# Packing 24 adjacency rows per code, four successive rows to a partition, in a graph-attention kernel on one core

## The chip, the cores and the metric

One Trainium2 chip, one of its cores. The metric is the device time of one execution in microseconds; the median of three runs stands for a kernel. The profile is one more execution, recorded by the hardware profiler.

## The reference

One graph-attention layer over 8192 nodes with 128 features, 4 heads of 32, after a layer norm and a relu, with the input added at the end. `adj` is an 8192 x 8192 float32 matrix of zeros and ones, 268 MB: each source node (a row) has an edge to a target node (a column) with probability 0.000488, and each node has one to itself, so that a target has about five sources.

```python
h = jnp.maximum(_layernorm(x, axis=-1), 0.0)
h_prime = (h @ weight.T).reshape(n, heads, f_out)
alpha_src = jnp.sum(h_prime * att_src, axis=-1)
alpha_dst = jnp.sum(h_prime * att_dst, axis=-1)
C = alpha_src[None, :, :] + alpha_dst[:, None, :]
adj_t = adj_matrix.T[..., None]
tau = adj_t * jnp.exp(jnp.maximum(0.2 * C, C))
att_weights = tau / jnp.sum(tau, axis=1, keepdims=True)
z = jnp.einsum('mnh,nhf->mhf', adj_t * att_weights, h_prime)
out = x + z.reshape(n, heads * f_out) + bias
```

## The kernel before, in words

The kernel reads the whole of `adj` once, finds the few ones in it, and computes only with them.

**Setup.** The first stage normalises x, projects it, and writes a table `node_table` in HBM with a row of 132 numbers for each node (4 logits and 128 projected features). GpSimd writes it in 16 groups of 512 rows (L410).

**Reading and packing.** The 8192 targets are 64 tiles of 128, in 8 bands of 8 tiles. A band is read in 16 chunks of 2 MB: 512 rows by 1024 columns. SyncE issues them (`load`, L358, one DMA per chunk) into a ring of 4 buffers. Before it issues chunk n it waits that TensorE has packed chunk n-4, and that chunk n-2 has landed (`IN_FLIGHT = 2`), so at most two are on their way. Partition p of a buffer holds row p of each of the chunk's four blocks of 128 rows. `pack_chunk` (L473) does 32 matmuls per chunk: a 128 x 128 tile of adjacency is the stationary operand, and the moving one is `pack_w`, 8 columns of powers of two, which turns 16 successive rows into one number, a *code* whose bits say which of the 16 sources have an edge. ScalarE copies the codes to SBUF (`keep_codes`, L633, L645). A target then has 512 codes, nearly all zero.

**The last band** is read in narrower pieces, so that its first targets are complete earlier (`LAST = (4, 2, 1, 1)`, `last_chunks`, L377): 8 chunks of 4 tiles' width, 4 of 2, and twice 2 of one tile's width, each 2 MB all the same, with rows of 2048, 1024 and 512 bytes. They are called chunks 0 to 15 of the last band. TensorE packs chunks 0 to 11 of it during the four pairs of the band before (three for each), and chunks 12 to 15 during the first pair of the last band.

**Searching.** VectorE works in 32 *pairs* of target tiles, numbered 0 to 31, four to a band. For each tile `find_codes` (L840 to L855) runs five searches over all codes of a target: the 8 largest, where they are, their removal, the next 8, and where those are. `decode` then takes up to three bits out of each code by its exponent, turns them into source numbers (code index times 16 plus the bit's position), and takes the 16 largest of 48. Then `list_edges` (L941, L944), `spread` on TensorE (L506), `pick_sources` (L958 to L974), one indirect DMA for each block of 128 edges on GpSimd (`gather`, L421, 12 for a pair), the logits and the weighting (L984 to L1000), the sums on TensorE (`sum_edges`, L521), and `finish`. All this is a pipeline by pairs: in the slot of pair q, VectorE searches for pair q, picks sources for pair q-1, weights for q-2 and finishes q-3, in an order written out by hand.

`pick_sources` of pair q waits for `edges_kept`, so for `spread` of pair q on TensorE and its copy on ScalarE (L671). TensorE runs `spread` of pair 28, the first of the last band, behind the packing of chunk 15. If a target has too many edges for the lists, a flag starts a dense computation, which these inputs do not need.

Of the kernel before, what the change touches and what calls it, by code (L numbers as in the profile page):

```python
# [30 lines left out]
PACK = 16  # L31
GPT = P // PACK
# [26 lines left out]

class Pair(NamedTuple):  # L60
# [7 lines left out]
def const_layout(n_codes):  # L68

    widths = [("before", P), ("slot", SLOTS), ("edge_of", BLOCKS), ("pack", GPT)]  # L70
    at, cols = 0, {}
    for name, w in widths:
        cols[name] = (at, at + w)
        at += w
    return cols, at


def gat_kernel(nc, x, adj, weight, att_src, att_dst, bias, eye, consts, edges, masks, out, force_dense=False):
# [7 lines left out]
    CODES = N // PACK  # L86
# [4 lines left out]
    BAND = 32  # L91
    BANDS = T // WIDE
    BP = WIDE // PAIR
    CT = BAND // WIDE
    CHUNKS = T // CT
    PER_PAIR = CHUNKS // BP
    STAGED = WIDE * CT * GPT
# [13 lines left out]
    assert CODES == 512 and LW * 3 <= 512  # L111

    cols, n_const = const_layout(CODES)
    table = nc.dram_tensor("node_table", (N, ROW), F32, kind="Internal").ap()

    with ExitStack() as ctx:
# [10 lines left out]
        ring = sb("ring", [P, RING, BAND * P])  # L127
# [6 lines left out]
        pack_w = sb("pack_w", [P, GPT], BF16)  # L134
# [51 lines left out]
        ones = of_target[:, 0, 0:P]  # L186
        gathered_all = gathered[:, :, :, :].rearrange("p u n c -> p (u n) c")
# [38 lines left out]
        def edge_view(ap):  # L226
# [9 lines left out]
            "normed turned relued projected rows_kept halves_kept rows_free biased "  # L236
# [60 lines left out]
        def last_chunks():  # L297

            at = 0
            for wide in LAST:  # L300
                for c in range(T * wide // BAND):
                    yield at, wide, c
                at += wide

# [16 lines left out]
        def _(sp):  # L321
# [51 lines left out]
            for n, (at_tile, wide, c) in enumerate(last_chunks(), (BANDS - 1) * CHUNKS):  # L373
                sp.wait_ge(S["packed"], n - RING + 1)
                landed(n - IN_FLIGHT)
                tiles, at_target = BAND // wide, ((BANDS - 1) * WIDE + at_tile) * P
                sp.dma_start(ring[:, n % RING].rearrange("p (t m) -> p t m", m=wide * P),  # L377
                             adj[c * tiles * P:(c + 1) * tiles * P, at_target:at_target + wide * P]
                             .rearrange("(t p) m -> p t m", p=P)).then_inc(ring_in[n % RING], 16)
            sp.wait_ge(S["z_stored"], 16 * (PAIRS + 1))  # L380
            sp.wait_ge(S["flag_ready"], 1)
            with sp.If(sp.value_load(flag[0:1, 0:1], min_val=0, max_val=P * 5) > 0):
                with sp.Fori(0, T) as m:
                    for c in range(DCHUNKS):
# [4 lines left out]
                        sp.dma_start(d_src[:, c % 2], table[c * DC * P:(c + 1) * DC * P, :]  # L389
                                     .rearrange("(t p) c -> p t c", p=P)).then_inc(S[f"d_src{c % 2}"], 16)  # L390
# [7 lines left out]
        def _(pool):  # L398
            pool.wait_ge(S["consts_in"], 16 * N_CONST_DMAS)
            with pool.Fori(0, GROUPS // ROW_BUFFERS) as i:  # L400
                for w in range(ROW_BUFFERS):
# [8 lines left out]
                    pool.dma_start(table[bass.ds(g * PG * P, PG * P), :].rearrange("(a p) c -> p a c", p=P),  # L410
                                   table_rows[w]).then_inc(rows_in[w], 16)

            for w in range(ROW_BUFFERS):
                pool.wait_ge(rows_in[w], 16 * GROUPS // ROW_BUFFERS)
            def gather(q, u, part=None):
# [4 lines left out]
                for b in range(own.start, own.stop):  # L420
                    pool.indirect_dma_start(gathered[:, u, b, 0:ROW], None, table[:, :],  # L421
                                            bass.IndirectOffsetOnAxis(src_idx[:, u, b:b + 1], 0),
                                            bounds_check=N - 1, oob_is_err=False
# [11 lines left out]
        def _(pe):  # L435
# [48 lines left out]
            def pack_last(first, last):  # L484

                for n, (_, wide, _) in enumerate(last_chunks(), (BANDS - 1) * CHUNKS):
                    if first <= n - (BANDS - 1) * CHUNKS < last:
                        pe.wait_ge(S["codes_kept"], n - STAGES + 1)
                        pe.wait_ge(ring_in[n % RING], 16 * (n // RING + 1))
                        pack_chunk(n % RING, n % STAGES, wide)  # L490
# [129 lines left out]
        def _(act):  # L620
# [7 lines left out]
            def keep_codes(band, buffer, c):  # L628
# [4 lines left out]
                nc.scalar.copy(codes[:, buffer, :, c * CT * GPT:(c + 1) * CT * GPT],  # L633
# [3 lines left out]
            def keep_last_codes(first, last):  # L637

                for n, (at_tile, wide, c) in enumerate(last_chunks(), (BANDS - 1) * CHUNKS):
                    if first <= n - (BANDS - 1) * CHUNKS < last:  # L640
                        if n == (BANDS - 1) * CHUNKS:
                            act.wait_ge(S["codes_free"], (BANDS - 2) * BP)
                        act.wait_ge(S["packed"], n + 1)
                        at_code, count = c * (BAND // wide) * GPT, BAND // wide * GPT
                        nc.scalar.copy(codes[:, (BANDS - 1) % 2, at_tile:at_tile + wide, at_code:at_code + count],  # L645
                                       ps_codes[:, n % STAGES, 0:STAGED].rearrange("p (b n) -> p b n", b=wide)
                                       ).then_inc(S["codes_kept"], 1)
# [12 lines left out]
            for c in range(GROUPS - 2, CHUNKS):  # L660
                keep_codes(0, 0, c)
            act.wait_ge(S["biased"], GROUPS)
# [73 lines left out]
        def _(dve):  # L736
# [42 lines left out]
            v.tensor_copy(pack_w[:, :], pack_f).then_inc(S["pack_ready"], 1)  # L779
# [45 lines left out]
            def find_codes(at, part=None):  # L825
# [3 lines left out]
                if at.band == BANDS - 1 if isinstance(at.band, int) else False:  # L829
                    tiles = at.pair * PAIR + (PAIR if part is None else part + 1)  # L830
                    dve.wait_ge(S["codes_kept"], (BANDS - 1) * CHUNKS + tiles * T // BAND)
# [263 lines left out]
            with dve.If(dve.value_load(flag[0:1, 0:1], min_val=0, max_val=P * 5) > 0):  # L1095
                with dve.Fori(0, T) as m:
# [7 lines left out]
                    for c in range(DCHUNKS):  # L1104
                        k = m * DCHUNKS + c
                        dve.wait_ge(S[f"d_adj{c % 2}"], m * (8 * DCHUNKS) + 16 * (c // 2 + 1))
                        dve.wait_ge(S[f"d_src{c % 2}"], m * (8 * DCHUNKS) + 16 * (c // 2 + 1))
# [52 lines left out]
```

## Time and profile before

| | us |
|---|---|
| median of 3 runs | 912.21 |
| lowest and highest | 911.34, 914.24 |
| the profiled execution | 907.84 |
| its span | 906.2 |

| engine | busy us | share of the span |
|---|---|---|
| TensorE matmul | 479.6 | 53% |
| VectorE | 655.7 | 72% |
| ScalarE | 129.6 | 14% |
| GpSimd | 474.6 | 52% |

The DMA queue of SyncE moved 273.31 MB in 95856 packets and took 80.6% of what the 16 DMA engines have in the span. A busy share is a mean over stages that have different limits. The kernel has two: up to about 809 us the ring is loaded, and after that the last pairs are worked off. The profile is read by stage: the digits in 40 slices show where the DMA engines stop being busy, and the chain of waits shows what each stage ends on.

### The profile page before, as it was taken

How to read it: one execution, taken by the hardware profiler on the slowest of the kernel's cores; microseconds unless marked ns; L12 is line 12 of the kernel's file. 1: busy time of each engine (PE TensorE's matmuls, PEld its weight loads, DVE VectorE, ACT ScalarE, POOL GpSimd, SP SyncE). 2: the span in 40 equal slices, each digit the busy share in tenths (PEclk: the TensorE clock that was granted, in tenths of full speed). 3: DMA queues.
4: the chain of work that ended last, by engine and by line, in shares of the span. 5: the costliest groups of instructions: out<-in, count | busy, mean ns of one | idle time of the engine just before them, and what ended most of it. 6: DMA issues, size and time to landing. Idle time of an engine off the chain costs nothing.

```text
span 906.2 us, 17736 instructions
## 1 busy us (share of the span) xinstructions
PE 479.6 (53%) x5897; PEld 455.0 (50%) x5897; DVE 655.7 (72%) x2282; ACT 129.6 (14%) x278; POOL 474.6 (52%) x420
## 2 busy tenths in 40 slices
PE   0555524564556656666666456656555545543344
PEld 0454414464556656655556455645555445543344
DVE  5622168686887688768885888678776888878883
ACT  1222101111111111111111111111111111101100
POOL 0343302754665466665555466536654666555574
PEclk9977555676775575556666677657777777768767
DMA  8999999999999999999999999999999999851111
GB/s 238 410 398 400 392 405 405 392 398 398 393 388 389 394 383 393 386 368 382 389 380 384 392 395 390 382 366 381 386 382 372 372 350 303 217 139 38 41 44 36
DMA packets 118230, 304.71 MB, mean 336 GB/s; under 512 B 10471, under 2 KB 44295, under 8 KB 118144
## 3 DMA queue, kind: packets, MB, share of 16 engines
q1 hardware_dynamic: 95856, 273.31, 80.6%
q0 software_dynamic: 13568, 26.08, 9.1%
q10 hardware_dynamic: 8720, 4.20, 1.6%
q8 instruction: 51, 0.84, 0.4%
q14 instruction: 35, 0.29, 0.1%
HBM read 299.25 MB, written 8.52 MB: 340 GB/s over the span
## 4 chain that ended last, share of the span: by engine, by line
DMA 77%; DVE 7%; issue 7%; POOL 5%; SPq 2%; PE 1%; ACT 0%; POOLq 0%; DVEq 0%; ACTq 0%
DMA ring<-in_adj 75%; POOL gathered L421 5%; DMA gathered<-node_table,src_idx 2%; SPq L328 1%; DVE of_target L944 1%; DVE codes_left L846 1%; DVE top_at L844 1%; PE ps_edge L506 1%; DVE top_at L855 1%; DVE top_code L840 0%; DVE top_code L851 0%; SPq L358 0%; DVE of_target L941 0%; SPq L330 0%; PE ps_edge L521 0%
## 5 line engine op out<-in xcount | busy, mean ns | idle before, releaser
L421 POOL DMA_INDIRECT gathered<-node_table,src_idx x384 | 441.5, 1150 | 342.0 <-DVE src_idx L974 195.1
L521 PE MATMUL ps_sum<-gathered,edge_rows 128*128 128x132 f32 x744 | 161.2, 408 | 131.8 <-DVE gathered L1000 131.8
L521 PEld LDWEIGHTS ps_sum<-gathered,edge_rows 128*128 128x128 f32 x744 | 154.1, 313 | 134.8 <-DVE gathered L1000 134.8
L473 PE MATMUL ps_codes<-pack_w,ring 128*128 128x8 bf16 x4096 | 124.1, 167 | 136.3 <-DMA ring<-in_adj 134.2
L473 PEld LDWEIGHTS ps_codes<-pack_w,ring 128*128 128x128 bf16 x4096 | 123.1, 101 | 145.0 <-issue 116.7
L506 PE MATMUL ps_edge<-lists,of_target 128*128 128x149 f32 x768 | 155.0, 369 | 37.9 <-ACT edge_rows L671 34.5
L506 PEld LDWEIGHTS ps_edge<-lists,of_target 128*128 128x128 f32 x768 | 138.5, 249 | 46.5 <-issue 43.0
L633 ACT COPY codes<-ps_codes 128x256 f32<-128x256 f32 x112 | 42.0, 375 | 363.7 <-PE ps_codes L473 354.0
L671 ACT COPY edge_rows<-ps_edge 128x894 f32<-128x894 f32 x64 | 57.9, 905 | 173.9 <-PE ps_edge L506 173.9
L840 DVE MAX8 top_code<-codes 128x8 f32<-128x512 f32 x64 | 41.3, 686 | 48.2 <-ACT codes L633 44.1
L944 DVE SCALAR_TENSOR_TENSOR of_target<-edge_no_sb,edge_end,of_target 128x768 f32<-128x768 uint16 x64 | 65.2, 1018 | 2.3
L1000 DVE TENSOR_TENSOR gathered<-gathered 128x1536 f32<-128x1536 f32 (+1 forms) x33 | 56.5, 1711 | 1.1
L497 PE MATMUL ps_misc<-degree,const_sb 128*128 128x2 f32 (+1 forms) x66 | 15.7, 307 | 74.5 <-DVE degree L916 74.5
L497 PEld LDWEIGHTS ps_misc<-degree,const_sb 128*128 128x128 f32 x66 | 13.2, 249 | 76.9 <-DVE degree L916 76.9
L851 DVE MAX8 top_code<-codes_left 128x8 f32<-128x512 f32 x64 | 41.3, 686 | 4.9 <-DVE codes_left L846 2.6
L855 DVE FIND_INDEX8 top_at<-top_code,codes_left 128x8 uint32<-128x512 f32 x64 | 43.1, 685 | 0.0
L844 DVE FIND_INDEX8 top_at<-top_code,codes 128x8 uint32<-128x512 f32 x64 | 43.1, 684 | 0.0
L846 DVE MATCH_REPLACE8 codes_left<-top_code,codes 128x512 f32<-128x512 f32 x64 | 42.8, 675 | 0.0
L941 DVE TENSOR_SCALAR of_target<-edge_no_sb,lists 128x768 f32<-128x768 uint16 x64 | 39.6, 618 | 1.1
L406 POOL TENSOR_TENSOR x_all<-x_all,edge_rows 128x512 f32 x16 | 20.5, 1280 | 28.7 <-DVE of_target L798 28.3
L265 DVE COPY gathered<-ps_edge 128x264 f32<-128x264 f32 x12 | 5.2, 433 | 36.4 <-PE ps_edge L462 36.4
L996 DVE TENSOR_TENSOR gathered<-tau,most_tau 128x48 f32<-128x48 f32 (+1 forms) x33 | 7.0, 211 | 33.3 <-ACT tau L677 33.3
(115 smaller groups left out, 464.8 us busy)
## 6 DMA issues: line engine op xcount, KB each, us to landing
ring<-in_adj SPq DMA_DIRECT2D x128, 2048.0 KB, 11.3
gathered<-node_table,src_idx POOLq DMA_INDIRECT x384, 2.6
out<-z_out ACTq DMA_DIRECT2D x31, 128.0 KB, 7.7
node_table<-gathered POOLq DMA_DIRECT2D x12, 264.0 KB, 7.1
node_table<-codes_left POOLq DMA_DIRECT2D x2, 264.0 KB, 6.8
node_table<-edge_rows POOLq DMA_DIRECT2D x2, 264.0 KB, 7.3
lists<-in_eye SPq DMA_DIRECT2D x4, 64.0 KB, 3.5
edge_no_sb<-in_edges SPq DMA_DIRECT2D x1, 192.0 KB, 4.4
```

Source lines behind the costliest of these rows:

```text
L421: pool.indirect_dma_start(gathered[:, u, b, 0:ROW], None, table[:, :], bass.IndirectOffsetOnAxis(src_idx[:, u, b:b + 1], 0), bounds_check= ...
L473: last = pe.matmul(ps_codes[:, stage, at_code:at_code + GPT], halves[:, t, b, :, 1], pack_w[:, :], start=True, stop=True)
L506: last = pe.matmul(ps_edge[:, e // 3, (e % 3) * LW:(e % 3 + 1) * LW], of_target[:, b, e * P:(e + 1) * P], lists[:, u, b, :], start=True, s ...
L521: last = pe.matmul(sums[:, b * VAL:(b + 1) * VAL], edge_rows[:, u, block, C_HOT:LW], gathered[:, u, block, HEADS:], start=(e == 0), stop=( ...
L633: nc.scalar.copy(codes[:, buffer, :, c * CT * GPT:(c + 1) * CT * GPT], ps_codes[:, c % STAGES, 0:STAGED].rearrange("p (b n) -> p b n", b=WIDE)
L671: nc.scalar.copy(edge_rows[:, u, b * BLOCKS:(b + 1) * BLOCKS, :].rearrange("p (k b) c -> p k b c", k=2), edge_view(ps_edge)).then_inc(S["e ...
L840: st.mark(v.max(first[b], codes_of[b]))
L844: st.mark(v.max_index(top_at[:, b, 0:TOP], first[b], codes_of[b]))
L846: last = v.match_replace(codes_left[:, b, :], first[b], codes_of[b], 0.0)
L855: st.mark(v.max_index(top_at[:, b, TOP:SLOTS], second[b], codes_left[:, b, :]))
L944: v.scalar_tensor_tensor(of_target[:, b, :], edge_no, edge_end[:, b:b + 1], of_target[:, b, :], ALU.is_lt, ALU.mult).then_inc(S["of_target ...
L1000: v.tensor_tensor(rows, rows, weight_of.unsqueeze(3).to_broadcast([P, count, HEADS, FO]), ALU.mult).then_inc(S["weighted"], 1)
```

## The change

A code now holds 24 sources in place of 16. A chunk of the wide bands has the same 512 rows as before, but partition p of the buffer now holds the four *successive* rows 4p to 4p+3 (`"(p t) m -> p t m"`). Six partitions, so 24 rows, make one code; there are 22 codes for 512 rows (the last is partly filled), and 16 x 22 = 352 for a target. The four 128 x 128 tiles of a chunk's target tile are now accumulated into one group of 22 numbers, each with its own 22 columns of `pack_w`. There are still 32 matmuls for a chunk, with 22 columns in place of 8.

The source number that `decode` computes is code index times 24 plus the bit. That runs over 16 x 528 numbers with gaps of 16 at each block's end, and `node_table` gets rows for the gaps, which GpSimd fills with zeros at the start. In the last band one DMA can no longer bring a chunk, since its rows belong to 2, 4 or 8 blocks of 512: `load` of a chunk becomes 2, 4 or 8 DMAs of 1 MB, 512 KB or 256 KB. The waits stay by chunk.

```diff
-PACK = 16
-GPT = P // PACK
+PACK = 24
+ROWS = 4
+LANES = PACK // ROWS
+CPC = -(-P // LANES)
+BLOCK = ROWS * P
+TABLE_BLOCK = CPC * PACK
...
-    CODES = N // PACK
+    CODES = N // BLOCK * CPC
...
-    table = nc.dram_tensor("node_table", (N, ROW), F32, kind="Internal").ap()
+    table = nc.dram_tensor("node_table", (BLOCKS_IN * TABLE_BLOCK, ROW), F32, kind="Internal").ap()
...
-        ring = sb("ring", [P, RING, BAND * P])
+        ring = sb("ring", [P, RING, ROWS * WIDE * P])
...
                 sp.dma_start(ring[:, k].rearrange("p (t m) -> p t m", m=WIDE * P),
-                             adj[c * CT * P:(c + 1) * CT * P, targets].rearrange("(t p) m -> p t m", p=P)
+                             adj[c * BLOCK:(c + 1) * BLOCK, targets].rearrange("(p t) m -> p t m", p=P)
                              ).then_inc(ring_in[k], 16)
...
-            for n, (at_tile, wide, c) in enumerate(last_chunks(), (BANDS - 1) * CHUNKS):
+            for n, at_tile, wide, block, blocks, _ in last_band:
                 sp.wait_ge(S["packed"], n - RING + 1)
-                landed(n - IN_FLIGHT)
-                tiles, at_target = BAND // wide, ((BANDS - 1) * WIDE + at_tile) * P
-                sp.dma_start(ring[:, n % RING].rearrange("p (t m) -> p t m", m=wide * P),
-                             adj[c * tiles * P:(c + 1) * tiles * P, at_target:at_target + wide * P]
-                             .rearrange("(t p) m -> p t m", p=P)).then_inc(ring_in[n % RING], 16)
+                behind = n - IN_FLIGHT - (BANDS - 1) * CHUNKS
+                if behind < 0:
+                    landed(n - IN_FLIGHT)
+                else:
+                    sp.wait_ge(ring_in[(n - IN_FLIGHT) % RING], last_band[behind].landed)
+                at_target = ((BANDS - 1) * WIDE + at_tile) * P
+                rows_of = ring[:, n % RING].rearrange("p (s t m) -> p s t m", s=blocks, t=ROWS)
+                for s in range(blocks):
+                    sp.dma_start(rows_of[:, s], adj[(block + s) * BLOCK:(block + s + 1) * BLOCK, at_target:at_target + wide * P]
+                                 .rearrange("(p t) m -> p t m", p=P)).then_inc(ring_in[n % RING], 16)
...
+            nc.gpsimd.memset(gap_rows, 0.0).then_inc(S["gap_zeroed"], 1)
+            pool.wait_ge(S["gap_zeroed"], 1)
+            pool.dma_start(table.rearrange("(c r) w -> c (r w)", r=TABLE_BLOCK)[:, BLOCK * ROW:TABLE_BLOCK * ROW],
+                           gap_rows).then_inc(S["gap_in"], 16)
...
-                halves = ring[:, k].bitcast(BF16).rearrange("p (t b m e) -> p t b m e", b=wide, m=P, e=2)
-                tiles = BAND // wide
-                for b in range(wide):
-                    for t in range(tiles):
-                        at_code = (b * tiles + t) * GPT
-                        last = pe.matmul(ps_codes[:, stage, at_code:at_code + GPT], halves[:, t, b, :, 1],
-                                         pack_w[:, :], start=True, stop=True)
+                blocks = WIDE // wide
+                halves = ring[:, k].bitcast(BF16).rearrange("p (s t b m e) -> p s t b m e", s=blocks, b=wide, m=P, e=2)
+                for s in range(blocks):
+                    for b in range(wide):
+                        at_code = (b * blocks + s) * CPC
+                        for t in range(ROWS):
+                            last = pe.matmul(ps_codes[:, stage, at_code:at_code + CPC], halves[:, s, t, b, :, 1],
+                                             pack_w[:, t, :], start=(t == 0), stop=(t == ROWS - 1))
...
-                nc.scalar.copy(codes[:, buffer, :, c * CT * GPT:(c + 1) * CT * GPT],
+                nc.scalar.copy(codes[:, buffer, :, c * CPC:(c + 1) * CPC],
...
-    consts[:, slice(*cols["pack"])] = (p[:, None] // PACK == np.arange(GPT)) * 2.0 ** (p[:, None] % PACK)
+    for t in range(ROWS):
+        at_pack = cols["pack"][0] + t * CPC
+        consts[:, at_pack:at_pack + CPC] = (p[:, None] // LANES == np.arange(CPC)) * 2.0 ** (p[:, None] % LANES * ROWS + t)
```

Two places in the order of instructions. The first is SyncE's queue in the last band, where the narrower chunks are issued; `128x32x128` is 128 partitions by 32 rows by 128 columns. Before, from chunk 10 on:

```order
L377 DMA ring<-in_adj 128x16x256 [waits ring_in0,packed]
L377 DMA ring<-in_adj 128x16x256 [waits ring_in1,packed]
L377 DMA ring<-in_adj 128x32x128 [waits ring_in2,packed]
L377 DMA ring<-in_adj 128x32x128 [waits ring_in3,packed]
L377 DMA ring<-in_adj 128x32x128 [waits ring_in0,packed]
```

And now, from chunk 11 on:

```order
L405 DMA ring<-in_adj 128x4x256 [waits ring_in1,packed]
L405 DMA ring<-in_adj 128x4x256 x3
L405 DMA ring<-in_adj 128x4x128 [waits ring_in2,packed]
L405 DMA ring<-in_adj 128x4x128 x7
L405 DMA ring<-in_adj 128x4x128 [waits ring_in3,packed]
```

A chunk of one tile's width is eight DMAs where it was one, and the first of the eight has the waits. Over the band there are 64 in place of 16.

The second place is TensorE in the middle bands, around the sums and the spreading of a pair. Before:

```order
L521 MATMUL ps_sum<-gathered,edge_rows 128x132 [waits z_scaled,weighted]
L521 MATMUL ps_sum<-gathered,edge_rows 128x132 x11
L473 MATMUL ps_codes<-pack_w,ring 128x8 [waits ring_in2,codes_kept]
L473 MATMUL ps_codes<-pack_w,ring 128x8 x31
L506 MATMUL ps_edge<-lists,of_target 128x149 [waits edges_kept,of_target_ready]
L506 MATMUL ps_edge<-lists,of_target 128x149 x5
```

And now:

```order
L556 MATMUL ps_sum<-gathered,edge_rows 128x132 [waits z_scaled,weighted]
L556 MATMUL ps_sum<-gathered,edge_rows 128x132 x11
L508 MATMUL ps_codes<-pack_w,ring 128x22 [waits ring_in2,codes_kept]
L508 MATMUL ps_codes<-pack_w,ring 128x22 x31
L541 MATMUL ps_edge<-lists,of_target 128x149 [waits edges_kept,of_target_ready]
L541 MATMUL ps_edge<-lists,of_target 128x149 x5
```

Nothing moved there: the packing keeps its place, its waits and its 32 matmuls, which have 22 columns.

## Rows read from the trace of the kernel before

**Rows 1.** The page, DMA digits and GB/s in 40 slices of 22.7 us.

```profile
DMA  8999999999999999999999999999999999851111
GB/s 238 410 398 400 392 405 405 392 398 398 393 388 389 394 383 393 386 368 382 389 380 384 392 395 390 382 366 381 386 382 372 372 350 303 217 139 38 41 44 36
```

**Rows 2.** The DMA queue's own waits, SyncE: total us, times, longest.

```profile
SPq L358 <- DMA ring<-in_adj: 507.9, 98, 7.3
SPq L345 <- DMA ring<-in_adj: 162.6, 28, 8.4
...
SPq L377 <- PE ps_codes L473: 4.4, 2, 3.9
```

**Rows 3.** The chain that ended last, from 787 us: start us, us, what.

```profile
787.14 21.86 DMA ring<-in_adj
...
809.13 0.99 PE ps_codes L473 x32
810.13 3.20 PE ps_edge L506 x12
813.40 0.91 ACT edge_rows L671
...
814.45 1.77 PE ps_edge L506 x12
816.25 0.91 ACT edge_rows L671
817.18 0.19 DVE place L958
```

**Rows 4.** Timeline of VectorE, pairs 29 and 31: start us, us [idle before].

```profile
810.85 0.18 DVE L921 TENSOR_TENSOR over_bits<-over_bits,rest 128x32 f32<-128x32 f32 x1
817.18 0.18 DVE L958 TENSOR_TENSOR place<-const_sb,edge_rows 128x12 f32<-128x12 f32 x1 [6.15 <-ACT edge_rows L671]
...
858.93 0.21 DVE L984 TENSOR_TENSOR logit<-gathered,edge_rows 128x48 f32<-128x48 f32 x1 [1.88 <-DMA gathered<-node_table,src_idx]
```

**Rows 5.** Groups of VectorE by form: xcount | busy us, mean ns | idle before.

```profile
L855 DVE FIND_INDEX8 top_at<-top_code,codes_left 128x8 uint32<-128x512 f32 x64 | 43.1, 685 | 0.0
...
L846 DVE MATCH_REPLACE8 codes_left<-top_code,codes 128x512 f32<-128x512 f32 x64 | 42.8, 675 | 0.0
...
L840 DVE MAX8 top_code<-codes 128x8 f32<-128x512 f32 x64 | 41.3, 686 | 48.2 <-ACT codes L633 44.1 <-DVE of_target L944 1.9
...
L906 DVE MATCH_REPLACE8 bit_at<-lists,cand 128x48 f32<-128x48 f32 x64 | 11.9, 193 | 0.0
...
L902 DVE MAX8 lists<-cand 128x8 f32<-128x48 f32 x64 | 10.4, 203 | 5.4 <-DVE cand L895 1.2
```

**Rows 6.** Timeline of GpSimd, first and last gathers of pairs 29 to 31.

```profile
840.99 0.99 POOL L421 DMA_INDIRECT gathered<-node_table,src_idx  x1 [4.33 <-DVE src_idx L974]
...
856.78 1.00 POOL L421 DMA_INDIRECT gathered<-node_table,src_idx  x1 [0.31 <-issue]
861.96 2.00 POOL L421 DMA_INDIRECT gathered<-node_table,src_idx  x1 [4.19 <-DVE src_idx L974]
...
877.77 1.00 POOL L421 DMA_INDIRECT gathered<-node_table,src_idx  x1 [0.30 <-issue]
...
894.53 1.00 POOL L421 DMA_INDIRECT gathered<-node_table,src_idx  x1 [0.30 <-issue]
```

**Rows 7.** Windows: engines' busy us (x), granted clock, DMA share, GB/s.

```profile
587.00:681.00 94.00, 52.82 (x700) 50.09 (x699) 74.09 (x254) 13.97 (x28) 53.35 (x47) 0.68 1.00 379
757.00:809.00 52.00, 21.54 (x284) 20.61 (x282) 42.84 (x148) 6.14 (x12) 32.30 (x29) 0.71 0.89 223
```

**Rows 8.** The tile ring: ns min/median/max, and first and last start us.

```profile
L358 SPq DMA_DIRECT2D ring<-in_adj x112: 367/373/508, 19.6 to 675.4; - x112
...
L377 SPq DMA_DIRECT2D ring<-in_adj x16: 367/368/6340, 680.8 to 787.1; - x16
```

**Rows 9.** Timeline of TensorE, sums and spreading of a late pair.

```profile
844.23 4.48 PE L521 MATMUL ps_sum<-gathered,edge_rows 128*128 128x132 f32 x24 [5.55 <-DVE gathered L1000]
848.54 1.68 PE L506 MATMUL ps_edge<-lists,of_target 128*128 128x149 f32 x12
```

**Rows 10.** Timeline of GpSimd, its first instruction of the setup.

```profile
28.91 1.25 POOL L406 TENSOR_TENSOR x_all<-x_all,edge_rows 128x512 f32 x1 [28.32 <-DVE of_target L798]
```

More of the change, by code:

```diff
@@ L57, in wait @@
         engine.wait_ge(self.sem, self.base + (self.n if n is None else n))
+class LastChunk(NamedTuple):
+    n: int
+    at_tile: int
+    wide: int
+    block: int
+    blocks: int
+    landed: int
 class Pair(NamedTuple):
@@ L68, in const_layout @@
 def const_layout(n_codes):
-    widths = [("before", P), ("slot", SLOTS), ("edge_of", BLOCKS), ("pack", GPT)]
+    widths = [("before", P), ("slot", SLOTS), ("edge_of", BLOCKS), ("pack", ROWS * CPC)]
     at, cols = 0, {}
@@ L90, in gat_kernel @@
     STAGES = 4
-    BAND = 32
+    BLOCKS_IN = N // BLOCK
     BANDS = T // WIDE
     BP = WIDE // PAIR
-    CT = BAND // WIDE
-    CHUNKS = T // CT
+    CHUNKS = BLOCKS_IN
     PER_PAIR = CHUNKS // BP
-    STAGED = WIDE * CT * GPT
+    STAGED = WIDE * CPC
     FIRST_BANDS = -(-3 // BP)
@@ L110, in gat_kernel @@
     X_PARTS = 4
-    assert CODES == 512 and LW * 3 <= 512
+    assert CODES == 352 and LW * 3 <= 512 and ROWS == PG
     cols, n_const = const_layout(CODES)
-    table = nc.dram_tensor("node_table", (N, ROW), F32, kind="Internal").ap()
+    table = nc.dram_tensor("node_table", (BLOCKS_IN * TABLE_BLOCK, ROW), F32, kind="Internal").ap()
     with ExitStack() as ctx:
@@ L297, in last_chunks @@
         def last_chunks():
-            at = 0
+            at, counts = 0, [16 * (BANDS - 1) * CHUNKS // RING] * RING
+            n = (BANDS - 1) * CHUNKS
             for wide in LAST:
-                for c in range(T * wide // BAND):
-                    yield at, wide, c
+                blocks = WIDE // wide
+                for block in range(0, BLOCKS_IN, blocks):
+                    counts[n % RING] += 16 * blocks
+                    yield LastChunk(n, at, wide, block, blocks, counts[n % RING])
+                    n += 1
                 at += wide
+        last_band = list(last_chunks())
+        assert len(last_band) == CHUNKS
         def waited(engine):
@@ L388, in _ @@
                                      .rearrange("(t p) m -> p t m", p=P)).then_inc(S[f"d_adj{c % 2}"], 16)
-                        sp.dma_start(d_src[:, c % 2], table[c * DC * P:(c + 1) * DC * P, :]
-                                     .rearrange("(t p) c -> p t c", p=P)).then_inc(S[f"d_src{c % 2}"], 16)
+                        for k in range(DC // ROWS):
+                            at_row = (c * (DC // ROWS) + k) * TABLE_BLOCK
+                            sp.dma_start(d_src[:, c % 2, k * ROWS:(k + 1) * ROWS, :], table[at_row:at_row + BLOCK, :]
+                                         .rearrange("(t p) c -> p t c", p=P)).then_inc(S[f"d_src{c % 2}"], 16)
                     sp.wait_ge(S["d_z_ready"], m + 1)
@@ L484, in pack_last @@
             def pack_last(first, last):
[L486 to L490, printed above, removed]
+                for chunk in last_band[first:last]:
+                    n = chunk.n
+                    pe.wait_ge(S["codes_kept"], n - STAGES + 1)
+                    pe.wait_ge(ring_in[n % RING], chunk.landed)
+                    pack_chunk(n % RING, n % STAGES, chunk.wide)
             def offsets(at, part=None):
@@ L637, in keep_last_codes @@
             def keep_last_codes(first, last):
[L639 to L647, printed above, removed]
+                for n, at_tile, wide, block, blocks, _ in last_band[first:last]:
+                    if n == (BANDS - 1) * CHUNKS:
+                        act.wait_ge(S["codes_free"], (BANDS - 2) * BP)
+                    act.wait_ge(S["packed"], n + 1)
+                    nc.scalar.copy(codes[:, (BANDS - 1) % 2, at_tile:at_tile + wide, block * CPC:(block + blocks) * CPC],
+                                   ps_codes[:, n % STAGES, 0:STAGED].rearrange("p (b n) -> p b n", b=wide)
+                                   ).then_inc(S["codes_kept"], 1)
             for g in range(GROUPS):
@@ L830, in find_codes @@
                     tiles = at.pair * PAIR + (PAIR if part is None else part + 1)
-                    dve.wait_ge(S["codes_kept"], (BANDS - 1) * CHUNKS + tiles * T // BAND)
+                    dve.wait_ge(S["codes_kept"], (BANDS - 1) * CHUNKS + tiles * CHUNKS // WIDE)
                 elif at.pair == 0:
```

18 lines of the change are left out of this document (11 added, 7 removed).

## The prediction

> **What bounds the kernel now.** I read the page's slices first. The DMA digit is 9 from the second slice to the 34th, at 350 to 410 GB/s for nearly all of it, and falls to 1 after the 36th [rows 1]. So the loads of the ring fill the span up to about 809 us, and something else the last 97 us. Next come the waits of SyncE's own queue, which say what holds the next load back: 507.9 + 162.6 us of waiting for a chunk to land, and 4.4 us in two waits for TensorE's packing in the last band [rows 2]. No load waits for VectorE in any amount. The whole length of the ring stage is therefore a matter of how fast the DMA engines move 2 MB chunks, two at a time.
>
> Then the chain of waits from 787 us on. The last load of the ring takes 21.86 us and lands at 809.0; TensorE packs it, and only then spreads pair 28, which stands behind it in its queue; the ScalarE copy ends at 817.2, and `pick_sources` of pair 28 starts at 817.18 [rows 3]. VectorE was done with everything else at 811.0 and stood idle for 6.15 us [rows 4]. So at 817 us VectorE has slack, and the last chunk decides.
>
> After that the chain runs over VectorE once (slot of pair 30) and then over GpSimd: the gathers of pair 29 go from 840.99 to 857.8, VectorE waits 1.88 us for them [rows 4], the gathers of pair 30 start at 861.96, and from there to the last gather at 894.53 GpSimd has no gap beyond its 0.3 us between two of them [rows 6].
>
> **The five searches.** At 512 columns they take 685, 675 and 686 ns. The same operations at 48 columns take 193 (replace) and 203 ns (max) [rows 5]. The slope is (686-203)/464 = 1.041 ns for a column of MAX8 and (675-193)/464 = 1.039 for MATCH_REPLACE8; FIND_INDEX8 has no narrow row and is taken at the same slope. From 512 to 352 columns each search loses 160 x 1.04 = 0.166 us. Five searches make 0.83 us for a tile, 1.66 us for a pair, 53 us for all 64 tiles. That is the large number of this change, and nearly all of it lies beside the loads: until 809 us no load waits for VectorE, so what it gains in pairs 0 to 29 only lengthens its own waits, the 6.15 us of slack among them.
>
> **What is left on the path.** After 817 us the only searches on the chain are those of pair 30: they bring the gathers of pair 29 forward by **1.66 us**. Those of pair 31's first tile (0.83 us) come before the 1.88 us wait for the gathers of pair 29 and make it longer. Those of its second tile come while GpSimd is busy without a gap: its sources have to be there at 877.77, and that end is set by twelve gathers at 1.3 us each, which are as many as before. So the end moves by 1.66 us, not by more.
>
> **Packing.** Still 32 matmuls for a chunk; the last chunk's took 0.99 us, 31 ns each [rows 3]. The new ones have 22 columns and accumulate four to a group. For the 22 columns and the accumulation the nearest rows are the sums, which accumulate (4.48 us for 24, 187 ns), and the spreading, which does not and has more columns (1.68 us for 12, 140 ns) [rows 9]. Their difference of 47 ns for a matmul is the upper end of the cost, 32 x 47 = 1.5 us for a chunk; the lower end is nothing. Over the ring it is hidden: TensorE is busy 52.8 us of 94 [rows 7], and 16 chunks at 1.5 us would add 24 us to such a stretch. On the path stands the last chunk alone. I take 0, since the weights of 128 columns still have to be loaded for each matmul and the moving part is the smaller one, and keep 1.5 us for the range. ScalarE copies 176 numbers where it copied 256, off the path.
>
> **Setup.** The memset of the gap rows and its DMA stand ahead of GpSimd's first instruction, before which it is idle for 28.32 us [rows 10]: hidden. If they took longer than that, ScalarE's first write into the second code buffer would be late. The constants grow by 80 columns, 41 KB, which at 400 GB/s [rows 1] is 0.1 us.
>
> **The loads.** This is where the uncertainty is, since 790 us of the span are theirs: 1% of it is 7.9 us, more than all the rest. Two things change. First, the order of rows: the same 512 rows with the same 4 KB pieces, but partitions lie four rows (128 KB) apart in place of one (32 KB), and the pieces of one partition 32 KB apart in place of 4 MB. No row of the trace shows the one against the other. The engines are at 0.99 to 1.0 of their time in the middle bands [rows 7], so there is little to win there. Second, the last band's 16 DMAs become 64. An issue takes 0.37 us on SyncE, but those of the narrow chunks took up to 6.34 us for one DMA [rows 8], which is to say that SyncE was held while its 4096 pieces went out; eight issues at 0.37 are 3.0 us, inside that. The pieces themselves are the same in number and size, the waits are by chunk as before, and two chunks in flight are up to 16 DMAs. I take 0 for both, because bytes, piece sizes and depth in flight stay; the ends are in the rivals.
>
> **Sum.** -1.66 (pair 30's searches) + 0 (packing) + 0.1 (constants) + 0 (loads) = -1.6 us on an execution of 907.84, which gives 906.2; on the median of 912.21, which is 4.4 us above the profiled execution, it gives **910.6 us**. A measurement of this kernel tells 0.3%, 2.7 us, from no change, so this is "the same".
>
> **Rival 1, slower: each further DMA costs the queue something.** The last band has 48 more, 28 of them in the last 52 us. If each costs its issue time of 0.37 us [rows 8] as a gap in the transfers, the last four chunks land 28 x 0.37 = 10.4 us later. The point from which it decides is zero: pair 28 already waits for the last chunk, so each us is paid in full. For it: this stretch is at 0.89 and not at 1.0 already [rows 7], the engines are not kept fed. Against it: up to 16 are in flight. The time is 910.6 + 10.4 = **921**. The other row order could do the same by another way, at 7.9 us for each 1% over the whole ring. Chance 0.25.
>
> The Trainium skill speaks for this rival. DMA: Bandwidth & Descriptors, section "Rules for kernel authors", asks for 1 MiB or more per DMA, and its section on the anatomy of one DMA gives, for GpSimd's queue, a fixed 2.0 us for each. Estimated by that page, 32 DMAs of 256 KB would take 32 x (2.0 + 0.6) = 83 us if they ran one after the other; the trace so far only shows what large DMAs do here. The same page, in "Latency and other measured facts", has copies slow down when the partitions' rows lie 2 MiB and more apart, but nearly not at 512 KiB; the change goes to 128 KiB, so by it no slowdown is due.
>
> **Rival 2, faster: the loads of the last band get denser.** One DMA of 4096 pieces is handed out in one go, with the DMA share at 0.89 over 52 us; smaller DMAs may feed the 16 engines more evenly, and successive rows may be read better. If the share rose to the 1.0 of the middle bands [rows 7], the stretch would shrink by 52 x 0.11 = 5.7 us. VectorE can follow, since it has its 6.15 us of idle time [rows 4] and gains 1.66 us in each pair before. The time is 910.6 - 5.7 = **904.9**. Against it: pieces of 512 bytes remain. Chance 0.30.
>
> **Rival 3: the searches do not scale with the columns,** or the packing's 1.5 us stands on the path and takes the gain away: **912.2**. The rows at 48 and 512 columns speak against the first. Chance 0.05.
>
> **How the numbers follow.** The forecast, with loads as before, has 0.40, between 908 and 913. With rival 3 it makes most of "same": 0.41 with what the edges take; "faster" is rival 2 and the forecast's own lower edge, 0.34; "slower" is rival 1, 0.25. The range goes from 903, a little below rival 2, to 920, just short of the full price of rival 1, whose smaller sizes are as likely.
>
> **What would show it.** Right: the searches at about 519 ns, VectorE busy some 53 us less in all, its idle time before `pick_sources` of pair 28 grown from 6 us to above 10, the last chunk landed near 809 us, and about 95 us from there to the end. Wrong: the landing moved. Earlier or later by more than 3 us tells for rival 2 or 1, and the place where it parts, before 681 us or after, tells the row order from the splitting. A wait of SyncE for packing of more than a few us would mean that TensorE's accumulation costs more than the 47 ns taken as its bound.

## The result: 1.7% faster, and nearly all of it where the prediction had put nothing

| | before | changed |
|---|---|---|
| median us | 912.35 | 897.05 |
| lowest, highest | 911.34, 914.24 | 895.46, 897.91 |
| profiled execution | 907.84 | 897.91 |
| its span | 906.2 | 896.0 |

The ratio is 0.983, with a 95% interval of 0.981 to 0.985; 910.6 us was forecast, and 903 to 920 was the range. The two profiled spans differ by 10.2 us and the medians by 15.3. The profiled execution of before was 4.4 us below its median, so the sizes below are held against the interval of the ratio, which is 13.7 to 17.7 us.

The page's slices of the changed kernel, to be laid beside [rows 1]:

```profile
DMA  8999999999999999999999999999999999981111
GB/s 233 400 373 390 396 398 400 394 396 396 397 386 389 390 390 385 391 383 372 386 388 384 394 379 385 394 371 378 383 390 386 380 365 346 283 204 38 41 43 38
```

The middle is as before; in the slices 34 to 36 there are 346, 283 and 204 GB/s where there were 303, 217 and 139. The waits of SyncE's queue, as in [rows 2] (L380 and L367 are the wide bands, L401 the last one):

```profile
SPq L380 <- DMA ring<-in_adj: 495.3, 98, 7.4
...
SPq L367 <- DMA ring<-in_adj: 76.3, 14, 9.5
SPq L401 <- DMA ring<-in_adj: 41.6, 11, 6.0
...
SPq L405 <- PE ps_codes L508: 0.2, 1, 0.2
```

The loads are still bound by their own landing. The chain at the end of the ring, beside [rows 3]:

```profile
794.40 6.55 DMA ring<-in_adj
...
801.10 1.00 PE ps_codes L508 x32
802.10 3.19 PE ps_edge L541 x12
...
805.37 0.92 ACT edge_rows L705
...
806.42 1.77 PE ps_edge L541 x12
808.21 0.91 ACT edge_rows L705
809.15 0.19 DVE place L992
```

It is the same chain, 8.0 us earlier: the last chunk lands at 801.0 and not at 809.0. From there to the span's end are 95.0 us, where there were 97.2. So 8.0 of the 10.2 us come from the loads and 2.2 from what follows (1.7 of them before the gathers of pair 29, 0.5 behind the last gather). Within the loads, the first DMA of the last band starts at 683.3 us (680.8 before [rows 8]), so its length fell from 128.2 to 117.7 us. The windows say in which part, beside [rows 7]; columns as there, first the changed kernel:

```profile
683.00:761.00 78.00, 45.71 (x578) 43.84 (x576) 61.79 (x230) 11.29 (x23) 49.57 (x44) 0.74 1.06 367
761.00:801.00 40.00, 19.45 (x236) 18.70 (x236) 33.43 (x120) 3.73 (x9) 26.63 (x23) 0.71 1.07 274
```

The kernel before in the stretch of the same 40 us:

```profile
761.00:801.00 40.00, 18.35 (x233) 17.74 (x230) 31.85 (x112) 4.21 (x10) 23.04 (x20) 0.70 0.88 216
```

The first twelve chunks take 78 us (76.2 before, up to the issue of chunk 12 at 757.0). The last four, one tile wide with pieces of 512 bytes, take 39.7 us from the first issue to the last landing, where they took 52.0: 274 GB/s against 216. The gain of the loads is all there, 12.3 us. Up to the first issue of chunk 12 the profile of the changed kernel is 4.3 us behind the other (761.3 against 757.0), and the landing is earlier by only the difference. Most of that lag looks like the spread between profiles: the first issue of the last band lies between 679.5 and 683.3 us in all profiles of this case with two chunks in flight. This was not tested further. Without it, 12.3 and 2.2 make 14.5 us, inside the interval of the ratio.

VectorE's groups, beside [rows 5]:

```profile
L889 DVE FIND_INDEX8 top_at<-top_code,codes_left 128x8 uint32<-128x352 f32 x64 | 32.4, 519 | 0.0
L880 DVE MATCH_REPLACE8 codes_left<-top_code,codes 128x352 f32<-128x352 f32 x64 | 32.1, 509 | 0.0
...
L874 DVE MAX8 top_code<-codes 128x8 f32<-128x352 f32 x64 | 30.6, 519 | 48.3 <-ACT codes L668 44.2 <-DVE of_target L978 1.6
```

They are 519, 509 and 519 ns; VectorE is busy 601.3 us and not 655.7. Its timeline before `pick_sources` of pair 28, beside [rows 4]:

```profile
803.36 0.18 DVE L955 TENSOR_TENSOR over_bits<-over_bits,rest 128x32 f32<-128x32 f32 x1
809.15 0.18 DVE L992 TENSOR_TENSOR place<-const_sb,edge_rows 128x12 f32<-128x12 f32 x1 [5.61 <-ACT edge_rows L705]
```

VectorE still waits for the last chunk, 5.61 us, though that chunk is 8 us earlier: VectorE is done with everything else at 803.5 and not at 811.0, 7.5 us earlier, by its shorter searches.

### The profile page after: what moved, and what is told of

Same layout as the page of the kernel before. It is cut to its first block, busy times and chain, and to the rows that moved or that the text cites. A ratio compares the mean times of both kernels' runs of the same rounds, so it can differ in the third digit from the quotient of the medians.

```text
span 896.0 us, 17787 instructions
## 1 busy us (share of the span) xinstructions
PE 483.5 (54%) x5897; PEld 458.4 (51%) x5897; DVE 601.3 (67%) x2282; ACT 121.5 (14%) x278; POOL 472.9 (53%) x422
## 4 chain that ended last, share of the span: by engine, by line
DMA 77%; SPq 7%; issue 5%; DVE 4%; POOL 4%; PE 2%; ACT 0%; POOLq 0%; ACTq 0%; DVEq 0%
DMA ring<-in_adj 76%; SPq L405 4%; POOL gathered L455 4%; PE ps_sum L556 1%; SPq L350 1%; DMA gathered<-node_table,src_idx 1%; PE ps_edge L541 1%; DVE gathered L1034 1%; SPq L380 0%; PE ps_codes L508 0%; SPq L352 0%; PE ps_edge L556 0%; DVE of_target L978 0%; DVE codes_left L880 0%; DVE top_at L878 0%
## 5 line engine op out<-in xcount | busy, mean ns | idle before, releaser
L508 PE MATMUL ps_codes<-pack_w,ring 128*128 128x22 bf16 x4096 | 125.4, 176 | 163.0 <-DMA ring<-in_adj 159.7
L668 ACT COPY codes<-ps_codes 128x176 f32<-128x176 f32 x112 | 34.7, 310 | 372.9 <-PE ps_codes L508 347.9
L874 DVE MAX8 top_code<-codes 128x8 f32<-128x352 f32 x64 | 30.6, 519 | 48.3 <-ACT codes L668 44.2
L992 DVE TENSOR_TENSOR place<-const_sb,edge_rows 128x12 f32<-128x12 f32 (+1 forms) x33 | 5.8, 176 | 49.5 <-ACT edge_rows L705 49.5
L439 POOL TENSOR_TENSOR x_all<-x_all,edge_rows 128x512 f32 x16 | 20.5, 1280 | 26.3 <-DVE of_target L832 25.9
L885 DVE MAX8 top_code<-codes_left 128x8 f32<-128x352 f32 x64 | 30.6, 519 | 5.0 <-DVE codes_left L880 2.6
L889 DVE FIND_INDEX8 top_at<-top_code,codes_left 128x8 uint32<-128x352 f32 x64 | 32.4, 519 | 0.0
L878 DVE FIND_INDEX8 top_at<-top_code,codes 128x8 uint32<-128x352 f32 x64 | 32.4, 519 | 0.0
L880 DVE MATCH_REPLACE8 codes_left<-top_code,codes 128x352 f32<-128x352 f32 x64 | 32.1, 509 | 0.0
```

Source lines behind the costliest of these rows:

```text
L508: last = pe.matmul(ps_codes[:, stage, at_code:at_code + CPC], halves[:, s, t, b, :, 1], pack_w[:, t, :], start=(t == 0), stop=(t == ROWS - 1))
L668: nc.scalar.copy(codes[:, buffer, :, c * CPC:(c + 1) * CPC], ps_codes[:, c % STAGES, 0:STAGED].rearrange("p (b n) -> p b n", b=WIDE)).then ...
L878: st.mark(v.max_index(top_at[:, b, 0:TOP], first[b], codes_of[b]))
L889: st.mark(v.max_index(top_at[:, b, TOP:SLOTS], second[b], codes_left[:, b, :]))
```

## The experiments

Ratios are to the kernel before, run on the same chip in turn. Theory S: splitting a chunk into several DMAs feeds the 16 DMA engines better. Theory O: the order of rows does it. Theory V: the shorter searches do.

### One part of the change at a time

**The split alone** (`e1_split_only`), in the kernel before, order of rows as it was:

```diff
-                sp.dma_start(ring[:, n % RING].rearrange("p (t m) -> p t m", m=wide * P),
-                             adj[c * tiles * P:(c + 1) * tiles * P, at_target:at_target + wide * P]
-                             .rearrange("(t p) m -> p t m", p=P)).then_inc(ring_in[n % RING], 16)
+                rows_of = ring[:, n % RING].rearrange("p (t m) -> p t m", m=wide * P)
+                for s in range(tiles // CT):
+                    at_row = (c * tiles + s * CT) * P
+                    sp.dma_start(rows_of[:, s * CT:(s + 1) * CT], adj[at_row:at_row + CT * P, at_target:at_target + wide * P]
+                                 .rearrange("(t p) m -> p t m", p=P)).then_inc(ring_in[n % RING], 16)
```

> The kernel before, with the last band's chunks brought by 2, 4 or 8 DMAs of four blocks of 128 rows each, in the old order of rows; nothing else changed. Theory S (splitting feeds the 16 DMA engines more evenly while the pieces are 512 bytes long, and that is the gain): the last chunk lands 8 to 12 us earlier and the time is 900 to 904 us, ratio 0.987 to 0.991. Theory O (the order of rows is the gain): ratio 1.00, 911 to 913 us. Theory V (VectorE's shorter searches are the gain): ratio 1.00.

Measured: 0.986 (0.984 to 0.989). TensorE's and VectorE's timelines:

```profile
797.74 1.82 PE L484 MATMUL ps_codes<-pack_w,ring 128*128 128x8 bf16 x64
```

```profile
807.53 0.17 DVE L969 TENSOR_TENSOR place<-const_sb,edge_rows 128x12 f32<-128x12 f32 x1
```

The gain is a little more than S expected, 897.9 us and not 900 to 904. The last two chunks are packed in one go, 64 matmuls without a gap: both had landed. VectorE has no wait before `pick_sources`. The split without the shorter searches gives most of the gain; V is out as the main cause.

**The order alone, in the last band** (`e2_last_order`): one DMA per chunk.

```diff
-                             .rearrange("(t p) m -> p t m", p=P)).then_inc(ring_in[n % RING], 16)
+                             .rearrange("(p t) m -> p t m", p=P)).then_inc(ring_in[n % RING], 16)
```

> The kernel before, with one DMA per chunk in the last band as before, but partition p holding successive rows (8, 16 or 32 of them) in the last band alone. The codes of the last band then stand for other rows than the source numbers say, so its output is that of other sources; the amount of work is the same. Theory O: the last four chunks take 40 us in place of 52, ratio 0.987. Theory S: ratio 1.00, 911 to 913 us. Theory V: 1.00.

Measured: 0.988 (0.986 to 0.990), the last packing at 798.7 us. So each of S and O was right about its own edit and wrong about the other: either edit alone gives the gain, and neither is needed for it. Both theories fall as they stood.

**The order alone, in the wide bands** (`e4_order_only`): the same edit in `load`.

> The kernel before, with partition p holding four successive rows in the seven wide bands (the last band as before). The codes then stand for other rows than the source numbers say, so the output is that of other sources; the amount of work is the same. If the order of rows matters in the wide bands, where nine tenths of the ring's time lie, the ratio moves off 1: 0.995 if it accounts for the 4 to 5 us of the medians' difference that the profiles' last band does not show. If not: 1.00, and the ring's first 112 chunks take 661 us as before.

Measured: 0.999 (0.998 to 1.001). The first 112 chunks took from 20.0 to 679.5 us. In the wide bands a partition reads 4 pieces of 4 KB, and it does not matter whether they are 4 MB or 32 KB apart.

**The changed kernel with searches over 512 columns** (`e3_wide_search`):

```diff
-        codes = sb("codes", [P, 2, WIDE, CODES])
+        codes = sb("codes", [P, 2, WIDE, SEARCHED])
...
+            nc.gpsimd.memset(codes[:, :, :, CODES:].rearrange("p a b c -> p (a b) c"), 0.0).then_inc(S["gap_zeroed"], 1)
```

> The changed kernel, with the codes of a target padded by 160 zero columns that are written once in the setup, so that the five searches run over 512 columns again. All else is as changed. Theory S or O, with the searches on the path only in pair 30: the gain stays but for 1.7 to 2.5 us, 899 to 900 us, ratio 0.985 to 0.987. Theory V: the gain goes, ratio 0.997 to 1.00.

Measured: 0.987 (0.984 to 0.989), against 0.983 for the changed kernel. The spans differ by 1.9 us (897.9 and 896.0). The ratios differ by 3.5 us, but their intervals overlap, so the size is not shown by them. The gain as a whole is not V's.

### What the two edits have in common

In the chunks of one tile's width, a partition of the kernel before reads 32 pieces of 512 bytes one after the other that lie 128 rows apart, and a row is 32 KB: a step of exactly 4 MB (4 MiB). "One after the other" is the order of the DMA's access pattern; the trace holds no addresses, so the order on the engines is not shown. Such a row of pieces is called a run below. The split cuts that run to 4 pieces; successive rows make the step 32 KB. Theory R: such a run is what is slow.

**As many DMAs, but the runs kept** (`e5_part_split`): the split divides the partitions.

```diff
+                own = P // (tiles // CT)
+                for s in range(tiles // CT):
+                    sp.dma_start(rows_of[s * own:(s + 1) * own], rows[s * own:(s + 1) * own]
+                                 ).then_inc(ring_in[n % RING], 16)
```

> The kernel before, with the last band's chunks brought by 2, 4 or 8 DMAs that divide the partitions (64, 32 or 16 of them each) and not the rows: as many DMAs of the same size as in the changed kernel, but every partition still reads 8, 16 or 32 pieces in a row that lie 4 MB apart. Theory S (smaller DMAs keep the engines fed): the gain is there, ratio 0.986 to 0.989, and the last issue starts near 792 us. Theory R (long runs of pieces at a step of 4 MB read slowly, and both the split by rows and the successive rows end such runs): no gain, ratio 0.998 to 1.002, last chunk landing near 809 us.

Measured: 1.092 (1.089 to 1.095), which neither theory had. The windows of its last band:

```profile
680.00:760.00 80.00, 32.14 (x362) 30.18 (x361) 44.99 (x143) 6.71 (x13) 35.73 (x33) 0.65 1.05 221
760.00:880.00 120.00, 41.05 (x459) 38.41 (x455) 62.12 (x221) 9.88 (x19) 39.48 (x36) 0.62 1.07 176
```

The DMA share is full, and the rate is 221 GB/s where the kernel before has 362 in the same window, so already in the first chunks, which gain nothing from the change. The packets themselves are slower: those of 2048 bytes took 159 ns in the mean and not 92, those of 512 bytes 61 and not 34. DMAs of 64, 32 or 16 partitions have a cost of their own here, whose reason was not tried, so this run does not tell R from S. It only shows that more and smaller DMAs are not good in themselves.

**Runs and DMAs kept, but the step no power of two** (`e6_step_127`):

```diff
+                step = P - 1 if wide == 1 else P
...
+                             bass.AP(tensor=adj.tensor, offset=c * tiles * P * N + at_target,
+                                     ap=[[N, P], [step * N, tiles], [1, wide * P]])).then_inc(ring_in[n % RING], 16)
```

> The kernel before, one DMA per chunk; in the four chunks of one tile's width the 32 blocks start 127 rows apart and not 128, so the step is 3.97 MB and no longer a power of two. The blocks then overlap by a row and the last rows of each half are left out, so the output is not of all sources; the work is the same. Theory R in the form that the power of two is to blame: the gain is there, ratio 0.986 to 0.990. Theory R in the form that any far step is slow: ratio 1.00. Theory S: 1.00.

Measured: 0.987 (0.986 to 0.989). Its windows:

```profile
757.00:799.00 42.00, 21.86 (x305) 21.20 (x306) 36.05 (x125) 5.33 (x12) 25.37 (x23) 0.72 1.01 263
```

One DMA per chunk, 32 pieces in a row nearly 4 MB apart, and 263 GB/s, with the last 2 us of the window behind the last landing; up to 797 us it is 275. A far step is not slow; this one was. S cannot explain this run.

**The step doubled** (`e9_step_256`): 8 MB, the even blocks in one chunk and the odd ones in the next.

```diff
+                first_row, step = (c * P, 2 * P) if wide == 1 else (c * tiles * P, P)
...
```

> The kernel before, one DMA per chunk; in the chunks of one tile's width a partition reads 32 pieces 256 rows (8 MB) apart, the even blocks of 128 rows in the first chunk and the odd ones in the second, in place of 128 rows (4 MB). The codes stand for other rows than the source numbers say, so the output is that of other sources; all rows are read and the work is the same. Theory R with the power of two: as slow as before or slower, ratio 1.00 to 1.02, last chunk at 809 us or later. If only the step of exactly 4 MB were to blame: 0.988.

Measured: 1.000 (0.998 to 1.002), and in its profile the last chunk is packed at 814.2 us, where the kernel before has 809.1:

```profile
814.22 0.99 PE L474 MATMUL ps_codes<-pack_w,ring 128*128 128x8 bf16 x32 [9.99 <-DMA ring<-in_adj]
```

**The run halved** (`e10_split_in_two`): the narrow chunks as two DMAs of 16 blocks, step 4 MB.

```diff
...
+                run = tiles // 2 if wide == 1 else tiles
...
```

> The kernel before, in the old order, with the four chunks of one tile's width in two DMAs each of 16 blocks, so that a partition reads 16 pieces of 512 bytes in a row at the 4 MB step, and not 32 or 4. If what counts is a run of more than some pieces, and 16 are still long: ratio 0.996 to 1.00. If 32 alone is too long: 0.987. In proportion: 0.993.

Measured: 0.985 (0.982 to 0.987), the full gain. Runs of 16 do no harm, 32 do. This edit also puts up to four DMAs in flight in place of two, and no run has the one without the other for pieces of 512 bytes. Chunks 8 to 11 of the kernel before have runs of 16 at 4 MB in one DMA each, with pieces of 1024 bytes, and lost nothing: their packets moved at 265 GB/s, 263 in the changed kernel. So with pieces of 1024 bytes a run of 16 is harmless without a split too. Where between 16 and 32 the harm begins was not tried.

The last four chunks of the kernels that tell the theories apart, counted in each trace from the first to the last packet of 512 bytes on SyncE's queue, one profile each:

| kernel | run of a partition | us | packets under way, mean | packets over 60 ns, of 16384 |
|---|---|---|---|---|
| before | 32 at 4 MB, one DMA | 49.0 | 11.3 | 717 |
| `e9_step_256` | 32 at 8 MB, one DMA | 52.0 | 11.1 | 904 |
| `e6_step_127` | 32 at 3.97 MB, one DMA | 36.4 | 14.7 | 173 |
| `e2_last_order` | 32 at 32 KB, one DMA | 36.9 | 14.3 | 151 |
| `e10_split_in_two` | 16 at 4 MB, two DMAs | 35.7 | 14.7 | 277 |
| `e1_split_only` | 4 at 4 MB, eight DMAs | 36.8 | 14.1 | 112 |
| changed | 4 at 32 KB, eight DMAs | 37.5 | 13.5 | 108 |

There are two levels, 49 to 52 and 36 to 38 us, and neither the number of DMAs nor the order of rows sorts the kernels into them; a run of 32 at a power of two does.

### What the shorter searches are worth once the loads no longer hide them

**The last chunk packed one pair later** (`e7_pack_later`), in the changed kernel; ScalarE's copy moves with it:

```diff
                 if first:
-                    pack_last(LEFT + 2, CHUNKS)
+                    pack_last(LEFT + 2, CHUNKS - 1)
+                if at.pair == 1:
+                    pack_last(CHUNKS - 1, CHUNKS)
```

> The changed kernel, with the last chunk packed (TensorE) and its codes copied (ScalarE) in the slot of pair 29 in place of pair 28, so that the spreading of pair 28 no longer stands behind its landing. If the landing of the last chunk is what VectorE waited 5.6 us for in the changed kernel, the time falls by 4 to 6 us to 891 to 893, ratio 0.977 to 0.979. If VectorE or GpSimd would have been late anyway: 896 to 897, ratio 0.983.

Measured: 0.978 (0.976 to 0.979), 889.7 us. VectorE no longer waits there:

```profile
800.53 0.17 DVE L996 TENSOR_TENSOR place<-const_sb,edge_rows 128x12 f32<-128x12 f32 x1
```

**The same with searches over 512 columns** (`e12_wide_search_later`), both edits as above:

> The changed kernel with the searches padded to 512 columns and the last chunk packed in the slot of pair 29. With 512 columns VectorE did not wait for the last chunk in pair 28, so the later packing can give nothing: 897 to 899 us, ratio 0.986 to 0.988, and the difference of 8 to 9 us to the same kernel with 352 columns is what the shorter searches are worth once no load hides them (seven pairs, 24 to 30, at 1.66 us are 11.6). If the searches were worth only pair 30's 1.66 us even then: 891 to 892.

Measured: 0.984 (0.982 to 0.987), span 897.4 against 889.3, with `pick_sources` of pair 28 at 808.76:

```profile
808.76 0.18 DVE L1000 TENSOR_TENSOR place<-const_sb,edge_rows 128x12 f32<-128x12 f32 x1
```

The time is a little over the first forecast's 897 to 899, and the ratio a little under its 0.986 to 0.988. With wide searches the later packing gives next to nothing (spans of 897.9 and 897.4). So the 160 columns are worth 8.1 us between these two profiles, 5.9 us by the ratios, and about 2 us in the changed kernel as it is.

**Three chunks in flight** (`e8_three_in_flight`), `IN_FLIGHT = 3` in the changed kernel:

> The changed kernel with three chunks in flight in place of two. If the engines run dry at the end of a chunk (theory S's cause, over the whole ring), the ring shortens: DMA engines gain up to a few per cent, 880 to 892 us. If the depth does not matter, or the ring's reads and the gathers only crowd each other: 895 to 900.

Measured: 0.983 (0.981 to 0.985), which is the changed kernel's ratio. The waits of its queue:

```profile
SPq L380 <- DMA ring<-in_adj: 362.8, 94, 7.0
SPq L329 <- PE ps_codes L508: 117.4, 83, 7.0
```

The waiting moved from the landing to TensorE's packing, which frees the ring's four buffers. In its profile the last chunk is packed at 797.0 us and not at 801.1, but the ratio shows no gain; the median of 893.8 us lies under the range of 895 to 900 because the kernel before, run beside it, was at 909.4 us.

**Both together** (`e11_later_and_three`):

> The changed kernel with both edits that were tried on it: the last chunk packed in the slot of pair 29, and three chunks in flight. The first took 5.6 us of waiting away, after which VectorE and GpSimd set the end from the start of pair 24 on; the second let the first seven bands end about 5 us earlier in its profile. If that carries over: 884 to 887 us, ratio 0.972 to 0.975. If three in flight only moves where the waits are: 889 to 891, ratio 0.978.

Measured: 0.976 (0.974 to 0.979), 890.5 us, not to be told from the later packing alone.

## Why the prediction was wrong

**The step that failed is "The loads … I take 0 for both, because bytes, piece sizes and depth in flight stay."** They stayed, and the last four chunks went from 52.0 to 39.7 us. What changed is a fourth thing that the prediction wrote down and did not price: the 32 pieces of a partition lay 4 MB apart. The runs show that this run of 32 at a power-of-two step was the cost (either edit ends it, a step of 127 rows ends it, one of 256 rows does not, 16 pieces do not have it). Why the chip is slow on it was not tried; the packets show only the trace of it. Those of 512 bytes took 33.8 ns in the mean and 27 in the median before, with 11.3 under way at a time, and 30.9 and 29 ns with 13.5 under way in the changed kernel. So most packets were as fast before, a few were much slower (717 over 60 ns against 108), and fewer were under way. That looks like some engines held up and the others waiting for them at `IN_FLIGHT = 2`, which is argued and not shown.

**Rival 2 named the side and the place, not the size.** It let the share of the last stretch rise from 0.89 to 1.0 and got 5.7 us. The share rose to 1.07, which by the same reckoning is 52 x (1 - 0.89/1.07) = 8.7 us. The ceiling of 1.0 was too low: the kernel before has 1.05 in its own window from 681 to 757 us. The other 3.6 us are pace: a share says that an engine has a packet, not that the packet goes fast, and at the pace of before (0.88 and 216 GB/s) a share of 1.07 would be 263 GB/s and not 274. Its first mechanism, engines fed more evenly by more DMAs, is refuted as the reason by the step of 127 rows, where one DMA per chunk has the gain. Its second, that successive rows may be read better, held in the narrow chunks (`e2_last_order`) and not in the wide bands (`e4_order_only`); the prediction gave no reason for it. The sign that was to tell the two apart, whether the landing parts before 681 us or after, could not do so: the order of rows changed in the last band as well, and there either edit alone has the gain. The range ended at 903 because of this term; 1.7 us of searches and 12.3 us of loads would have given 898 from the median of 912.2.

**The page was read for the wrong distance.** The Trainium skill, DMA: Bandwidth & Descriptors, "Latency and other measured facts", has copies at less than half speed where rows lie a large power of two apart (4 MiB) and at full speed with a few KiB added. The prediction held this against the distance between partitions, which the change raised to 128 KB, and found no harm. The 4 MB were inside the partition, in the kernel before, and the change took them away. The runs show a like effect at that other place (32 KB off the 4 MB step restores the rate), put its size for these reads at 216 against 274 GB/s, and find it only for runs of 32. Going under the 1 MiB per DMA that the same page of the Trainium skill asks for in "Rules for kernel authors", and that stood for rival 1, did no harm here: 256 KB each at up to 16 in flight.

**Rival 1** did not come. 28 further DMAs in the last stretch cost nothing that shows: the last four chunks took 36.8 us with the split alone and 36.9 with the order alone.

**The searches** were right to the nanosecond (0.166 us each, 54.4 us of busy time less, 53 forecast), and so was where they lie: beside the loads. GpSimd's gathers after them, beside [rows 6]:

```profile
831.26 0.99 POOL L455 DMA_INDIRECT gathered<-node_table,src_idx  x1 [2.63 <-DVE src_idx L1008]
...
847.08 1.00 POOL L455 DMA_INDIRECT gathered<-node_table,src_idx  x1 [0.30 <-issue]
852.23 2.00 POOL L455 DMA_INDIRECT gathered<-node_table,src_idx  x1 [4.15 <-DVE src_idx L1008]
...
884.86 0.99 POOL L455 DMA_INDIRECT gathered<-node_table,src_idx  x1 [0.30 <-issue]
```

From `pick_sources` of pair 28 to the start of pair 29's gathers are 22.1 us, 23.8 before: the 1.66 us of pair 30, and no more after it (pair 30's gathers start 21.0 us later in both). The forecast that VectorE's idle time would grow above 10 us was wrong, 5.61, as it supposed a landing at 809.

**Packing, setup:** the last chunk's packing took 1.00 us against 0.99, and all 4096 matmuls 125.4 against 124.1 us, so 22 columns and the accumulation cost next to nothing, as taken. GpSimd's first work of the setup still waits for VectorE, 25.9 us.

## What to carry to other kernels

Write out the addresses that one partition reads one after the other, not only their number and size. A step that is a large power of two is worth a trial with a few rows more or less before anything else is blamed, above all where the pieces are short and many. And a saving that is hidden beside a transfer is not lost. It turns up once the wait that hides it is moved: here moving one packing step by a pair gave another 4.7 us by the ratios.

## What the runs showed of the hardware, unexpected

- Four chunks with 32 pieces of 512 bytes in a row took 49.0 us at a step of 4 MB, 52.0 at 8 MB and 36.4 at 3.97 MB. With 16 pieces in a row nothing was lost.
- DMAs of 16 to 64 partitions ran at 176 to 221 GB/s at a full DMA share (1.05 to 1.07), and made the kernel 9% slower.
- The issue of a wide chunk takes SyncE 543 ns with successive rows, where it was 373 with rows 128 apart [rows 8], with the same number of pieces:

```profile
L380 SPq DMA_DIRECT2D ring<-in_adj x112: 539/543/627, 19.9 to 677.8; - x112
...
L405 SPq DMA_DIRECT2D ring<-in_adj x64: 539/843/2681, 683.3 to 794.4; - x64
```
